# Message passing on a graph: two of the 25 tiles of a chunk get their source rows without an indirect gather

## The diff under test

From the third chunk on, tile 4 of group 2 and tile 4 of group 4 of each chunk have no gather. Of their 256 edges, 208 get their source rows through TensorE: the start keeps the transposed normed nodes in SBUF (`pairs`, two nodes to a column of 128 values), VectorE copies 88 and ScalarE 120 of its columns, one by one at addresses read from a list into registers, to PSUM; VectorE multiplies them by a mask that keeps the wanted half of each pair, and TensorE multiplies the result with W1a written twice (`W_dup`) and adds it into the PSUM of the edge product. The other 48 rows are fetched from the message table by SyncE, one DMA to a row, at addresses read into registers. The copies of one chunk are made during the chunk before it, in five turns. The lists are made in the start from the source indices and kept in DRAM. The places of the five window sums of a chunk are now read into registers together. One PSUM bank instead of two holds the sums by destination. SyncE loads edge features at the head of its step, and indices at its end. Of two buffers that shared no memory before, the staging of the message table now lies in the gather ring.

```diff
+LEFT_TILES = ((2, 4), (4, 4))
+LEFT = len(LEFT_TILES) * TILE
+ROWS = 48
+ROWS_AT = LEFT - ROWS
+DVE_COLS = range(0, 88)
+ACT_COLS = range(88, ROWS_AT)
+DVE_TURNS = (20, 16, 16, 16, 20)
+ACT_TURNS = (24, 24, 24, 24, 24)
...
+        pairs = sb("pairs", [128, NODES // 2])
...
+        dve_ps = ps[:, 5, BANK - len(DVE_COLS):BANK]
+        act_ps = ps[:, 3, 0:len(ACT_COLS)]
...
+        def runs(wanted):
+            found = []
+            for e in wanted:
+                if found and found[-1][0] + found[-1][1] == e and found[-1][1] < 24:
+                    found[-1][1] += 1
+                else:
+                    found.append([e, 1])
+            return found
...
 # SyncE
+            def load_lists(c, par):
+                sp.dma_start(pair[par][:, 0:ROWS_AT], pair_dram[bass.ds(c, 1), 0:ROWS_AT]).then_inc(list_in[par], 16)
+                for j in range(2):
+                    sp.dma_start(half[j * D:(j + 1) * D, par, 0:ROWS_AT],
+                                 half_dram[j, bass.ds(c, 1), 0:ROWS_AT].broadcast_to((D, ROWS_AT))
+                                 ).then_inc(list_in[par], 16)
+            def load_row_list(c, par):
+                sp.dma_start(row[par][:, :], row_dram[bass.ds(c, 1), :]).then_inc(row_list_in[par], 16)
+            def fetch_rows(par):
+                s = par * CG + LEFT_TILES[-1][0]
+                t = LEFT_TILES[-1][1]
+                for r0, n in runs(range(ROWS)):
+                    _, listed = nc.values_load_multi_w_load_instructions(
+                        row[par][0:1, r0:r0 + n], [mybir.EngineType.SP], min_val=0, max_val=4 * D * (NODES - 1),
+                        skip_runtime_bounds_check_because="made from src, which holds rows of x")
+                    for r, value in enumerate(listed):
+                        e = TILE - ROWS + r0 + r
+                        sp.dma_start(G[e:e + 1, s, t * D:(t + 1) * D], P_flat[:, held_at(value, 0, NODES * D, D)]
+                                     ).then_inc(row_in[par], 16)
...
-            def step(c, par, n, waits=True, next_idx=True):
-                if next_idx:
-                    if waits:
-                        sp.wait_ge(g_in[(1 - par) * CG + CG - 1], n * (16 * GT))
-                    load_idx(c + 1, 1 - par)
+            def step(c, par, n, lists, waits=True, next_idx=True, next_lists=True, next_rows=True):
                 sp.wait_ge(z_ok, (c - 1) * CG)
                 load_edges(c, par)
                 if waits:
                     sp.wait_ge(nd.o, c - 2)
                 load_nodes(c - 2, par, hx_in[par])
+                if next_lists:
+                    if waits:
+                        sp.wait_ge(cols_ok, c - 2)
+                        sp.sem_inc(rows_step, 1)
+                    load_lists(c + 1, 1 - par)
+                sp.wait_ge(row_list_in[par], lists * 16)
+                sp.sem_inc(rows_step, 1)
+                if waits:
+                    sp.wait_ge(zg_ok, c * CG + (LEFT_TILES[-1][0] + 1 - RING))
+                    sp.sem_inc(rows_step, 1)
+                fetch_rows(par)
+                if next_idx:
+                    if waits:
+                        sp.wait_ge(g_in[(1 - par) * CG + CG - 1], n * (16 * LAST_GATHERS))
+                        sp.sem_inc(rows_step, 1)
+                    load_idx(c + 1, 1 - par)
+                if next_rows:
+                    load_row_list(c + 2, par)
...
 # GpSimd
                     for t in range(GT):
-                        gather(G[:, s, t * D:(t + 1) * D], P_dram, par, q * GT + t, g_in[s])
+                        if (q, t) not in LEFT_TILES:
+                            gather(G[:, s, t * D:(t + 1) * D], P_dram, par, q * GT + t, g_in[s])
...
 # ScalarE
+            def fill(par, q):
+                at = sum(ACT_TURNS[:q])
+                for e0, n in runs(ACT_COLS[at:at + ACT_TURNS[q]]):
+                    _, listed = nc.values_load_multi_w_load_instructions(
+                        pair[par][0:1, e0:e0 + n], [mybir.EngineType.Activation], min_val=PAIRS_AT,
+                        max_val=PAIRS_AT + 2 * NODES - 4, skip_runtime_bounds_check_because="made from src, which holds rows of x")
+                    for e, value in zip(range(e0, e0 + n), listed):
+                        k = e - ACT_COLS[0]
+                        last = nc.scalar.copy(act_ps[:, k:k + 1], pairs[:, held_at(value, PAIRS_AT, NODES // 2)])
+                if q == CG - 1:
+                    last.then_inc(act_filled, 1)
...
+            def exp_relu(c, par, q, first=False, fills=True, later=False):
                 slot = (par + q) % 2
                 act.wait_ge(zg_ok, c * CG + (q + 1))
                 if not (first and q < 2):
                     act.wait_ge(s_ok, c * CG + (q - 1))
+                if fills and q == 0:
+                    act.wait_ge(list_in[1 - par], 48 if isinstance(c, int) else (turn[0] + (1 + par)) * 48)
+                    if not (isinstance(c, int) and c < RAW):
+                        act.wait_ge(cols_ok, c - 1)
                 nc.scalar.activation(E[:, slot, :], Z[:, slot, :], ACT.Exp, bias=ln_alpha[:, :])
                 nc.scalar.activation(relu_ps(slot), Z[:, slot, :], ACT.Relu).then_inc(er_ok, 1)
+                if fills and not later:
+                    fill(1 - par, q)
...
-                exp_relu(c, par, 0)
+                exp_relu(c, par, 0, fills=fills, later=True)
                 node_hT(m, nd)
+                if fills:
+                    fill(1 - par, 0)
-                exp_relu(c, par, 1)
-                exp_relu(c, par, 2)
+                exp_relu(c, par, 1, fills=fills)
+                exp_relu(c, par, 2, fills=fills, later=True)
                 node_exp(m, nd)
+                if fills:
+                    fill(1 - par, 2)
-                exp_relu(c, par, 3)
+                exp_relu(c, par, 3, fills=fills, later=True)
                 node_vT(m, nd)
+                if fills:
+                    fill(1 - par, 3)
-                exp_relu(c, par, 4)
+                exp_relu(c, par, 4, fills=fills, later=True)
                 node_store(m, par, nd, o_out[par])
+                if fills:
+                    fill(1 - par, 4)
...
 # VectorE
+            def fill(par, q):
+                at = sum(DVE_TURNS[:q])
+                for e0, n in runs(DVE_COLS[at:at + DVE_TURNS[q]]):
...
+                        last = nc.vector.tensor_reduce(out=dve_ps[:, k:k + 1], in_=pairs[:, held_at(value, PAIRS_AT, NODES // 2)],
+                                                       op=ALU.add, axis=AX.X)
+                if q == CG - 1:
+                    last.then_inc(dve_filled, 1)
+            def choose_halves(c, par):
+                dve.wait_ge(dve_filled, c - 1)
+                at = slice(DVE_COLS[0], DVE_COLS[-1] + 1)
+                nc.vector.tensor_tensor(cols[:, par, at], dve_ps, half[:, par, at], ALU.mult)
+                dve.wait_ge(act_filled, c - 1)
+                at = slice(ACT_COLS[0], ACT_COLS[-1] + 1)
+                nc.vector.tensor_tensor(cols[:, par, at], act_ps, half[:, par, at], ALU.mult).then_inc(cols_ok, 1)
...
                 nc.vector.tensor_tensor(Z[:, slot, :], rows, z_ps(slot), ALU.add).then_inc(zg_ok, 1)
+                if q == 0 and not (isinstance(c, int) and c < RAW):
+                    choose_halves(c, par)
+                    if fills:
+                        dve.wait_ge(cols_ok, c - 1)
+                        dve.sem_inc(cols_step, 1)
+                if fills:
+                    fill(1 - par, q)
                 dve.wait_ge(er_ok, c * CG + (q + 1))
...
 # TensorE
                     last = mm(z_ps(slot)[:, t * D:(t + 1) * D], ea[par][0:D + 1, e0:e0 + TILE], W_edge[:, :],
-                              start=True, stop=True)
+                              start=True, stop=not (offloaded and (q, t) in LEFT_TILES))
+                    if offloaded and (q, t) in LEFT_TILES:
+                        if (q, t) == LEFT_TILES[0]:
+                            pe.wait_ge(cols_ok, c - 1)
+                            pe.sem_inc(cols_step, 1)
+                        k0 = LEFT_TILES.index((q, t)) * TILE
+                        last = mm(z_ps(slot)[:, t * D:(t + 1) * D], cols[:, par, k0:k0 + TILE], W_dup[:, :],
+                                  start=False, stop=True)
```

More of the change, by code:

```diff
@@ L65, with build @@
 NODE_Y = 128
+LEFT_TILES = ((2, 4), (4, 4))
[6 more added lines that the diff above has]
+ACT_TURNS = (24, 24, 24, 24, 24)
+assert sum(DVE_TURNS) == len(DVE_COLS) and sum(ACT_TURNS) == len(ACT_COLS)
+ROUND = 8388608.0
+PAIRS_AT = 16512
+ACC_AT = 41536
 M = NODES // CHUNKS
+GATHERS = [GT - sum(g == q for g, _ in LEFT_TILES) for q in range(CG)]
+LAST_GATHERS = GATHERS[CG - 1]
 assert M * CHUNKS == NODES and M <= 128
-def build(nc, x, src_t, dst_t, dst_first, edge_t, u0, W1a, b1a, W1bT, b1b, W2a, b2a, W2b, b2b, out):
+def build(nc, x, src_t, src_left, dst_t, dst_first, edge_t, u0, W1a, b1a, W1bT, b1b, W2a, b2a, W2b, b2b, out):
```

(204 more changed lines are left out.)

25 lines of the change are left out of this document (13 added, 12 removed).

## The computation

```python
h = relu(layernorm(x))
e = concat([h[src], edge_attr], axis=1)            # 400000 x 128
e = selu(e @ W1a + b1a) @ W1b + b1b
mean = segment_sum(e, dst) / max(counts, 1)        # 12500 x 64
v = concat([h, mean, u[0]], axis=1)
x + (selu(v @ W2a + b2a) @ W2b + b2b)
```

## Where the time went without the edit

| | before |
|---|---|
| time, median of 3 runs | 3925.47 us (3925.42 to 3926.75) |
| the profiled execution | 3927.14 us |
| its span | 3925.3 us |
| PE (TensorE) busy | 2294.0 us, 58% |
| DVE (VectorE) busy | 1136.9 us, 29% |
| ACT (ScalarE) busy | 698.7 us, 18% |
| POOL (GpSimd) busy | 2949.6 us, 75% |
| mean granted TensorE clock | 0.508 of 2.4 GHz |

### Its profile

How to read it: one execution, slowest core, us unless ns; L and a number is a source line. 1 busy time by engine, 2 the same in 40 slices (tenths; PEclk the granted TensorE clock), 3 DMA queues, 4 the chain that set the end, 5 groups by cost and what they waited for, 6 DMA issues and landing times.

```text
span 3925.3 us, 49055 instructions
## 1 busy us (share of the span) xinstructions
PE 2294.0 (58%) x13733; PEld 2220.8 (57%) x13733; DVE 1136.9 (29%) x3460; ACT 698.7 (18%) x1852; POOL 2949.6 (75%) x3133
## 2 busy tenths in 40 slices
PE   5856555555565555555555556555555555555555
PEld 5855555555555555555555555555555555555554
DVE  6422222222222222222322222222222222222222
ACT  5211111111111111111111111111111111111111
POOL 7777777777777777777777777777777777777775
PEclk8555555555555555555555555555555555555555
DMA  6332222232222223222222322222232222223222
GB/s 162 69 58 54 54 54 54 54 61 57 54 54 54 54 54 61 56 54 54 54 54 54 62 56 54 54 54 54 54 62 55 54 54 54 54 54 62 56 54 42
DMA packets 172671, 228.08 MB, mean 58 GB/s; under 512 B 112523, under 2 KB 112523, under 8 KB 164526
## 3 DMA queue, kind: packets, MB, share of 16 engines
q0 software_dynamic: 100000, 102.60, 14.4%
q1 hardware_dynamic: 58596, 121.06, 14.3%
q10 hardware_dynamic: 14058, 4.23, 0.9%
HBM read 218.05 MB, written 9.60 MB: 58 GB/s over the span
## 4 chain that ended last, share of the span: by engine, by line
POOL 72%; issue 24%; PE 1%; POOLq 1%; ACT 0%; DVE 0%; DMA 0%; DVEq 0%; ACTq 0%
POOL G L371 71%; POOL raw L371 1%; POOLq L393 1%; PE ps L901 0%; POOLq L394 0%; PE ps L888 0%; PE ps L855 0%; POOLq L401 0%; ACT acc L464 0%; DMA raw<-x,idx 0%; PE ps L866 0%; DVE raw L622 0%; ACT x_sb L538 0%; DMA G<-message_table,idx 0%; DMA idx<-src_t 0%
## 5 line engine op out<-in xcount | busy, mean ns | idle before, releaser
L371 POOL DMA_INDIRECT G<-message_table,idx x3075 | 2901.3, 944 | 937.2 <-issue 936.9
L901 PE MATMUL ps<-W_edge,ea 65*128 65x64 f32 x6250 | 1456.0, 420 | 1186.5 <-DMA ea<-edge_t 1185.6
L901 PEld LDWEIGHTS ps<-W_edge,ea 65*128 65x128 f32 x6250 | 1396.5, 331 | 1208.5 <-issue 1207.9
L888 PE MATMUL ps<-hot,S 128*65 128x32 f32 x6250 | 796.7, 295 | 379.7 <-DVE S L706 379.0
L888 PEld LDWEIGHTS ps<-hot,S 128*65 128x65 f32 x6250 | 751.3, 230 | 424.7 <-DVE S L706 424.5
L501 ACT ACTIVATE E<-Z,ln_alpha 128x320 f32<-128x320 f32 x625 | 350.8, 561 | 3175.0 <-DVE Z L704 3175.0
L704 DVE TENSOR_TENSOR Z<-G,ps 128x320 f32<-128x320 f32 x615 | 299.9, 488 | 1844.6 <-DMA G<-message_table,idx 1063.4
L706 DVE SCALAR_TENSOR_TENSOR S<-E,ps 128x320 f32<-128x320 f32 x625 | 304.9, 488 | 607.0 <-ACT ps L502 607.0
L502 ACT ACTIVATE ps<-Z 128x320 f32<-128x320 f32 x625 | 263.1, 421 | 0.0
L697 DVE TENSOR_TENSOR hot<-ps,dstl 128x160 f32<-128x160 f32 x625 | 201.2, 322 | 29.5 <-issue 25.5
L689 DVE TENSOR_TENSOR acc<-acc,ps 65x32 f32 x625 | 114.8, 184 | 227.5 <-issue 225.8
(11 more groups left out here) (88 smaller groups left out, 515.0 us busy)
## 6 DMA issues: line engine op xcount, KB each, us to landing
ea<-edge_t SPq DMA_DIRECT2D x125, 800.0 KB, 6.6
G<-message_table,idx POOLq DMA_INDIRECT x3075, 2.4
hx<-normed SPq DMA_DIRECT2D x125, 25.0 KB
hx<-x SPq DMA_DIRECT2D x125, 25.0 KB
out<-o_st ACTq DMA_DIRECT2D x125, 25.0 KB
idx<-src_t SPq DMA_DIRECT2D x125, 12.5 KB, 1.8
dstl<-dst_t SPq DMA_DIRECT2D x1, 1562.5 KB, 13.9
x_sb<-x SPq DMA_DIRECT2D x2, 672.0 KB
```

The costliest lines, as they stand in the source:

```text
L371: pool.indirect_dma_start(dst_rows, None, table, bass.IndirectOffsetOnAxis(idx[par][:, tile:tile + 1], 0)).then_inc(signal, 16)
L888: last = mm(agg_ps((par + q + 1) % 2), S[:, pq, t, :], hot[:, pq, t, :], start=(t == 0), stop=(t == GT - 1))
L901: last = mm(z_ps(slot)[:, t * D:(t + 1) * D], ea[par][0:D + 1, e0:e0 + TILE], W_edge[:, :], start=True, stop=True)
```

## Measured

The edit saved 7.2% of the run time.

| | before | after |
|---|---|---|
| time, median | 3926.11 us (4 runs, 3925.42 to 3927.03) | 3643.12 us (4 runs, 3642.11 to 3646.92) |
| the profiled execution | 3927.14 us | 3646.92 us |
| its span | 3925.3 us | 3645.1 us |
| gathers from the message table | 3075 | 2829 |

The ratio of after to before is 0.9281, 95% interval 0.9265 to 0.9297: 283 us less.

What follows compares the result with a forecast made beforehand. The prediction took GpSimd's queue of gathers to bound the kernel: 3925 - 307 for 246 gathers + 15 for setup and the end = 3633, and a little for late chunks: 3645 us, 3605 to 3950 in 8 of 10 cases.

Steps and rivals of the forecast that it cites:

- this term: GpSimd's gather queue: two gathers fewer in each of 123 chunks, 246 x 1.248 = 307 us off the time.
- the open question: Engines given added work: whether each stays under the 28.7 us a chunk that GpSimd's remaining gathers take.
- the thinnest margin: ScalarE a chunk: copies 13.2 us, own work 5.2, loads 1.8, waits for VectorE about 4; 24 to 25 us.
- VectorE 25.4 us: VectorE a chunk: 8.56 us busy before, 88 reductions at 0.17 us make 15, five address loads 1.8.
- SyncE 22 us: SyncE a chunk: 48 one-row transfers at 0.39 us make 18.7 us, with nine others about 22.
- The strongest way to the other side: ScalarE copies don't overlap: 35 us a chunk against 31.2, time near 4390 us; slower given 0.23.
- The address lists: Five address loads a chunk at about 0.36 us, 1.8 us each on VectorE and ScalarE; load time in no row.
- 15 us for setup and the end: Start and end of the kernel: 15 us added, 3925 - 307 + 15 = 3633 us.
- 12 us for chunks that are late: Chunks in which ScalarE or SyncE is late: a little added, from 3633 to 3645 us.
- the reserve: Time added back after the gather saving: 15 us for setup and end, a little for late chunks, reaching 3645 us.

## Looking back

### Why the prediction was right

**The main cause of the measured outcome** is the length of GpSimd's queue of gathers. It bounded the kernel before and bounds it after. 246 gathers at 1.248 us are 307 us; with these gathers cut alone, and nothing put in their place, the kernel took 3618.9 us against 3925.3, 306.4 us less. With them put back beside all of the added work it took 3944.1 us, and the gain was gone. The prediction took this term as the whole gain; it held.

**Whether the added work fits under 28.7 us a chunk**, the time of the 23 gathers that are left, was the open question, and it fits with 4.8 us to spare: with five more gathers of each chunk left out, the others went on at 23.9 us a chunk. The prediction had named ScalarE as the thinnest margin (24 to 25 us), given VectorE 25.4 us and SyncE 22 us. SyncE was the one that set the 23.9 us, so its sum was about 2 us too low and the order of the three was wrong. The timeline of the changed kernel shows the terms:

```profile
2001.90 2.29 ACT L631 COPY ps<-pairs 128x1 f32 x24 [0.49 <-issue]
...
2004.01 17.18 SPq L375 DMA_DIRECT2D G<-message_table  x48
...
2005.49 1.07 DVE L873 TENSOR_REDUCE ps<-pairs 128x1 f32 x16 [0.57 <-issue]
```

and a stretch of SyncE's queue with 22 of the transfers and no load between them:

```profile
2014.29 6.90 SPq L375 DMA_DIRECT2D G<-message_table  x22
```

- SyncE: the 17.18 us hold 48 transfers and one of their two loads of 24 addresses. A transfer follows the one before after (6.90 - 0.23) / 21 = 0.318 us, where 0.39 was taken: 15.3 us a chunk instead of 18.7. The two loads take 3.3 us, and the prediction had no term for them. What is left of the 23.9 us, 5.3 us, goes to the other transfers and the steps between them, where 3.3 were taken.
- ScalarE: one copy takes (2.29 - 0.15) / 23 = 0.093 us where 0.11 was taken, 11.2 us for 120 instead of 13.2. Loads and waits take 8.0 us a chunk (6.4 of idle time before the copies, which is 782.7 us in 123 chunks, and 1.6 of waits for VectorE's masked columns, by the row below) where 1.8 and 4 were taken. With 16.6 us of busy time that makes 24.6 us: the forecast of 24 to 25 was met because two wrong terms cancel.
- VectorE: one reduction takes (1.07 - 0.15) / 15 = 0.061 us where 0.17 was taken, 5.4 us for 88 instead of 15. With 13.8 us busy and 4.4 of idle time before the reductions VectorE needs about 18 us, not 25.4.

```profile
ACT E L644 <- DVE cols L885: 194.1, 121, 3.8
```

**The strongest way to the other side** was that copies with loaded addresses don't overlap (35 us a chunk). They do: one takes 152 ns and the next begins 93 ns after it. The Trainium skill, in "ScalarE: Activation LUTs" under "What ACT_TABLE_LOAD costs", gives 186 ns + 0.833 ns a column for an activation with immediate scale and bias and an overlap of 93 ns back to back. By these figures of the page the estimate is 94 ns from start to start, and the trace agrees with its 93 ns. It differs in the parts: the single copy was shorter here, 152 ns, and overlaps the next by 59 ns.

**The address lists** were mis-sized: 0.36 us a list was taken, from an idle time in which one address is loaded. These are the loads in the trace, one line each for ScalarE (24 values), VectorE (16 or 20) and SyncE (24), with duration in ns as least, median and most:

```profile
L626 ACTq TENSOR_LOAD <-x_sb x615: 1472/1496/1855, 110.1 to 3601.0; - x154
```

```profile
L868 DVEq TENSOR_LOAD <-x_sb x615: 1096/1102/1375, 109.6 to 3596.9; - x154
```

```profile
L370 SPq TENSOR_LOAD <-row x246: 1589/1672/1797, 109.4 to 3583.3; - x123
```

Five loads cost ScalarE 7.5 us of its queue a chunk instead of 1.8. It did no harm, for two reasons. A part of it is hidden, since a queue loads while its engine still works on exp and relu: in the chunk from 2000 us the copies of four turns began 0.3 to 0.7 us behind the work before them. In the fifth turn it was 4.5 us, behind a store of nodes that waits for VectorE. And the rest fits into the slack below 28.7 us. On SyncE nothing runs beside the queue, and its two loads count in full.

**The 15 us for setup and the end and 12 us for chunks that are late** came to 24 us (283 us of 307 arrived), at other places than thought. No chunk in the loop is late; 18.4 us are one wait at the start, where GpSimd, a ring ahead, stands still until SyncE has sent the one-row transfers of two chunks and then the indices. With the indices sent ahead of these transfers in chunks 4 to 7 the kernel took 3628.0 us, 15.1 us less. The rest is the start: the first gather into the ring began 7.7 us later in the profiled execution and 3.2 to 4.5 us later in the profiles of three kernels with the same start. GpSimd waits there for the message table and the next indices. SyncE issues the last part of the table at 68.6 us and the indices behind it at 69.5, in the kernel before at 55.4 and 56.3. Which part of the new start makes it later no run shows.

The forecast of 3645 us was 2 us off 3643.1 because the large term was exact, which is the mechanism, and because the reserve was of the right size, which is luck: 27 us were kept back and 24 were lost, the greater part to a wait that the prediction did not name.

### What to carry to other kernels

When one engine issues a fixed queue of like operations without a gap, the gain of taking some out is their number times their spacing, as long as every other engine's sum stays below the new period. To see how far that holds, leave out more of the bounding operations than planned and look at the period: here it stopped at 23.9 us, and the chain named SyncE. An engine whose queue issues many small transfers should send what others wait for ahead of them; with the next indices moved so, this kernel gained 15.1 us, all of it at the start.

### What the runs showed of the hardware

- Loading addresses into registers is cheap for one and dear for many. On VectorE one value took 305 ns in the kernel before, and in the changed one 16 values about 1100 ns and 20 values 1349 ns (the loads from 2004.4 and 2026.5 us); 24 values took 1496 ns on ScalarE and 1672 ns on SyncE. From one value on VectorE to 24 on ScalarE that is (1496 - 305) / 23 = 52 ns a value. The load of one value:

```profile
L686 DVEq TENSOR_LOAD <-base_i x625: 299/305/549, 88.8 to 3907.8; - x157
```

- The Trainium skill, in "DMA: Bandwidth & Descriptors" under "Latency and other measured facts", gives such a load a floor of about 600 ns; the trace of the kernel before has 305 ns for one value, so here the measurement decides.
- A one-column copy on ScalarE repeats every 93 ns and a one-column reduction on VectorE every 61 ns, each with an address from a register.
- A transfer of one row of 256 bytes by SyncE, its address from a register, takes its queue 0.318 us, less than the 0.39 us from one transfer of 100 rows to the next in the kernel before. The loads of the addresses come on top.
- 48 such transfers a chunk did not slow the indirect gathers: their mean stayed between 943 and 945 ns in every kernel.
